# A sorted-neighbour graph layer: network products moved beside MAX8, four one-hots moved to GpSimd

## The edit

One slot of chunk 7, two of chunk 9 and one of chunk 11 are compared by GpSimd and not by VectorE. GpSimd takes its products of class 0 ahead of the node numbers, VectorE does less MAX8 work before class 0's network and more after it, and ITEMS has the coefficient products at other places. The multiplication of the output bias by the mask becomes eight instructions with a scalar operand each. The scatters of blocks 1 to 3 stay together, ahead of those of block 0.

```diff
-TOP_UNTIL = (11000, 20000, 20000, 23000, 25000, 27000, 33000)
+TOP_UNTIL = (11000, 14500, 22000, 26000, 29000, 32000, 35000)
...
-COEFS = [(TOP, a, b) for a, b in TOP_COEFS] + [(c.index, a, b) for c in KLASS for a, b in c.coef_chunks]
+COEFS = ([(TOP, a, b) for a, b in TOP_COEFS[:2]] + [(c.index, a, b) for c in KLASS[:3] for a, b in c.coef_chunks]
+         + [(TOP, a, b) for a, b in TOP_COEFS[2:]] + [(c.index, a, b) for c in KLASS[3:] for a, b in c.coef_chunks])
...
+BY_POOL = {7: 1, 9: 2, 11: 1}
...
-         *hots(1), *gathers(1), *rows(2), ("nodes", 0), ("counts", 2), *coefficients(TOP)[2:], *coefficients(0), *coefficients(1), *hots(2),
-         *rows(3), *gathers(2), ("counts", 3), *hots(3), *rows(4), *coefficients(2), *gathers(3), ("counts", 4), *hots(4),
-         *coefficients(3), *gathers(4), *coefficients(4), ("first", 0), ("sum", 1), ("sum", 2), ("sum", 3), ("itself", 0), ("sum", 4),
+         *hots(1), *gathers(1), *coefficients(0), *rows(2), ("nodes", 0), ("counts", 2),
+         *mixed(rows(3), coefficients(1) + hots(2)), *gathers(2), ("counts", 3), *mixed(rows(4), coefficients(2) + coefficients(TOP)[2:]),
+         *hots(3), *gathers(3), ("counts", 4), *hots(4),
+         *coefficients(3)[:1], ("first", 0), *coefficients(3)[1:], ("sum", 1), *gathers(4), ("itself", 0), *coefficients(4), ("sum", 2),
+         ("sum", 3), ("sum", 4),
...
+            def one_hots_by_pool(i):
+
+                k, a, b = CHUNKS[i]
+                c = KLASS[k]
+                to = homes[i].rearrange("p (t h n) -> p t h n", t=TILES, h=2)
+                made, end = made_slots(i), made_slots(i) - BY_ACT.get(i, 0)
+                pool.wait_ge(sorted_copied, (c.range + 1) * TILES)
+                if FREE_AFTER[i]:
+                    pool.wait_ge(gathered, FREE_AFTER[i])
+                for n in range(end - BY_POOL[i], end):
+                    last = pool.tensor_scalar(to[:, :, :, n * c.cols:(n + 1) * c.cols], key_t[:, :, :, c.first:c.end],
+                                              b - made + n - 0.5, None, ALU.is_equal)
+                last.then_inc(hot_by_pool, 1)
+
...
             counts_hot(1)
+            one_hots_by_pool(7)
+            pool.wait_ge(class_sorted, 1)
+            sum_class(0)
+            one_hots_by_pool(9)
...
-            steps.link(pool.tensor_tensor(rest[:, :, :], bc(bias2[:, :].unsqueeze(1), wide), bc(mask_at[:, :].unsqueeze(2), wide), ALU.mult))
+            for b in range(TILES):
+                steps.did(pool.tensor_scalar(rest[:, b, :], bias2[:, :], mask_at[:, b:b + 1], None, ALU.mult))
...
-            for n, ready in enumerate((1, 2, 3, 4, 5)):
-                pool.wait_ge(class_sorted, ready)
+            for n in range(1, len(KLASS)):
+                pool.wait_ge(class_sorted, n + 1)
                 sum_class(n)
-                if n + 3 < len(RANGES):
-                    counts_hot(n + 3)
+                if n == 1:
+                    one_hots_by_pool(11)
+                if n + 2 < len(RANGES):
+                    counts_hot(n + 2)
...
-                    for s in range(a, b - BY_ACT.get(i, 0)):
+                    mine = b - BY_ACT.get(i, 0) - BY_POOL.get(i, 0)
...
-                    if chunk_next[0] <= last:
+                    if chunk_next[0] <= last and n >= first_made:
                         make_one_hots(last, SLOTS_BETWEEN)
...
-            sort(1, LAST_CHUNK[2], 1)
+            sort(1, LAST_CHUNK[2], 1, 3)
...
-            make_one_hots(LAST_CHUNK[3], MOST_SLOTS)
+            make_one_hots(LAST_CHUNK[4], MOST_SLOTS)
             top8(TOP_UNTIL[4])
-            sort(3, LAST_CHUNK[4], 1)
-            make_one_hots(LAST_CHUNK[4], MOST_SLOTS)
+            sort(3, 0, 1)
...
-                pe.wait_ge(onehot_made, i + 1)
+                pe.wait_ge(onehot_made, i + 1 - sum(n <= i for n in ALL_BY_POOL))
+                if i in BY_POOL:
+                    pe.wait_ge(hot_by_pool, list(BY_POOL).index(i) + 1)
```

More of the change, by code:

```diff
@@ L268, in chunk_width @@
     return GROUP_WIDTH[a] if k == TOP else made_slots(i) * KLASS[k].cols
+ALL_BY_POOL = [i for i, n in BY_POOL.items() if n + BY_ACT.get(i, 0) == made_slots(i)]
 HOMES, FREE_AFTER, _used = {}, {}, []
@@ L309 @@
 ITEMS = [("own", 0), *rows(1, 0, 2), ("counts", 0), *gathers(TOP), *rows(1, 2), *coefficients(TOP)[:2], *gathers(0), ("counts", 1),
-         *hots(1), *gathers(1), *rows(2), ("nodes", 0), ("counts", 2), *coefficients(TOP)[2:], *coefficients(0), *coefficients(1), *hots(2),
-         *rows(3), *gathers(2), ("counts", 3), *hots(3), *rows(4), *coefficients(2), *gathers(3), ("counts", 4), *hots(4),
-         *coefficients(3), *gathers(4), *coefficients(4), ("first", 0), ("sum", 1), ("sum", 2), ("sum", 3), ("itself", 0), ("sum", 4),
+         *hots(1), *gathers(1), *coefficients(0), *rows(2), ("nodes", 0), ("counts", 2),
[3 more added lines that the diff above has]
+         ("sum", 3), ("sum", 4),
          ("output", 0), ("output", 1)]
+COEF_ITEMS = [i for kind, i in ITEMS if kind == "coefs"]
+assert COEF_ITEMS == list(range(len(COEFS)))
 ACT_CHUNKS = [i for kind, i in ITEMS if kind == "hot"]
@@ L440, in program @@
         mask_widened, mask_turned = sem("mask_widened"), sem("mask_turned")
-        peaks_set, hot_by_act = sem("peaks_set"), sem("hot_by_act")
+        peaks_set, hot_by_act, hot_by_pool = sem("peaks_set"), sem("hot_by_act"), sem("hot_by_pool")
         own_gathered, own_placed = sem("own_gathered"), sem("own_placed")
@@ L598, in _ @@
             pool.wait_ge(weights_loaded, 16 * 5)
-            steps.link(pool.tensor_tensor(rest[:, :, :], bc(bias2[:, :].unsqueeze(1), wide), bc(mask_at[:, :].unsqueeze(2), wide), ALU.mult))
+            for b in range(TILES):
+                steps.did(pool.tensor_scalar(rest[:, b, :], bias2[:, :], mask_at[:, b:b + 1], None, ALU.mult))
+            steps.wait()
             pool.wait_ge(x_gathered, 16 * len(LAST_BLOCKS))
@@ L861, in one_hots @@
                     to = homes[i].rearrange("p (t h n) -> p t h n", t=TILES, h=2)
-                    for s in range(a, b - BY_ACT.get(i, 0)):
+                    mine = b - BY_ACT.get(i, 0) - BY_POOL.get(i, 0)
+                    if mine == a:
+                        continue
+                    for s in range(a, mine):
                         yield i
@@ L880, in make_one_hots, with sort @@
                     slots -= 1
-            def sort(k, last, finds=0):
+            def sort(k, last, finds=0, first_made=0):
                 c = KLASS[k]
@@ L887, in sort @@
                     dve.wait_ge(own_placed, len(GROUPS) + 1)
-                for pairs in c.stages:
+                for n, pairs in enumerate(c.stages):
                     for op, apart_by, by, a, b, to, piece in pairs:
```

## The program it belongs to

```python
h = relu(layernorm(x))                      # per graph: 1024 nodes x 64 features
adj_ = where(eye, 1, adj)                   # 0/1 edges, self edge included
rem = drop every 2nd neighbour of nodes with more than 10; rem |= rem.T
nd = where(rem, 0, adj_) > 0
s = sort(where(nd[..., None], h[:, None], inf), axis=2)   # each feature over the node's neighbours
agg = sum over tau in (.25, .5, .75) of w * (s[lo] + frac * (s[hi] - s[lo]))  # quantiles at tau * (nv - 1)
y = (relu((h + agg) @ W1 + b1) @ W2 + b2) * mask
out = x + y
```

## The kernel as it stood

| what | value |
|---|---|
| time, median of 3 runs | 173.28 us |
| the profiled execution's own time | 175.13 us |
| span of its slowest core (core 1) | 173.4 us |
| spans of the other cores | 168.8 to 171.6 us |
| VectorE busy | 149.2 us (86%) |
| TensorE matmul busy | 131.2 us (76%) |
| ScalarE busy | 84.0 us (48%) |
| GpSimd busy | 58.5 us (34%) |
| chain that ended last: PE, DVE | 40%, 35% |

### One profiled run, no edit

One profiled execution on the slowest core, in us unless ns is written; L12 is line 12 of the kernel. 1 busy time (PEld: TensorE's weight loads), 2 busy tenths in 40 slices (PEclk: granted clock), 3 DMA queues, 4 the chain that ended last, 5 costly groups with the idle time before them and its releaser, 6 DMA issues.

```text
span 173.4 us, 4402 instructions; the slowest of 8 cores (168.8 to 173.4 us)
## 1 busy us (share of the span) xinstructions
PE 131.2 (76%) x1570; PEld 97.5 (56%) x1570; DVE 149.2 (86%) x731; ACT 84.0 (48%) x188; POOL 58.5 (34%) x132
## 2 busy tenths in 40 slices
PE   3859997469937999959999993799968859970120
PEld 1336764246635656749766983479657848960120
DVE  5758999795899996999999999999769979999710
ACT  2946799966541434850422953668179353030010
POOL 8395100001910090000200029950049044505883
PEclk9999999957995799996999997559999999996555
DMA  5996330000000000000000000000000000001231
GB/s 184 239 345 201 87 71 0 2 4 0 2 6 4 0 4 2 0 4 0 4 2 4 0 4 17 0 0 4 0 0 6 4 2 4 0 4 9 16 16 22
DMA packets 3849, 5.50 MB, mean 32 GB/s; under 512 B 2592, under 2 KB 2720, under 8 KB 3808
## 3 DMA queue, kind: packets, MB, share of 16 engines
q1 hardware_dynamic: 2240, 2.75, 5.6%
q10 hardware_dynamic: 592, 2.10, 4.0%
q0 software_dynamic: 992, 0.33, 2.3%
HBM read 4.92 MB, written 0.52 MB: 31 GB/s over the span
## 4 chain that ended last, share of the span: by engine, by line
PE 40%; DVE 35%; DMA 8%; ACT 7%; issue 5%; POOL 2%; ACTq 1%; DVEq 1%
PE pair L1214 17%; PE pair L1123 11%; DMA adj_in<-in_adj 8%; DVE found L929 6%; DVE early L931 6%; DVE early L890 4%; DVE perm L740 3%; PE pair L1237 3%; DVE early L713 2%; PE pair L1139 2%; DVE perm L707 2%; DVE perm L708 2%; ACT filled L1420 2%; PE pair L1204 2%; ACT coef L1473 1%
## 5 line engine op out<-in xcount | busy, mean ns | idle before, releaser
L890 DVE TENSOR_TENSOR early<-early 128x116 f32<-128x116 f32 (+14 forms) x130 | 39.0, 359 | 3.6 <-ACT early L1437 3.5
L1123 PE MATMUL pair<-perm,key 128*128 128x304 f16 (+3 forms) x256 | 31.2, 287 | 1.4 <-ACT key_t L1414 1.4
L1123 PEld LDWEIGHTS pair<-perm,key 128*128 128x128 f16 x256 | 25.0, 106 | 7.2 <-issue 2.5
L584 POOL TENSOR_SCALAR count_hot<-count,counted 128x96 f16<-128x96 f16 (+4 forms) x6 | 10.6, 1775 | 52.3 <-ACT count L1459 52.3
L1214 PE MATMUL pair<-adj_in,feat_hi 128*64 128x240 f16 (+7 forms) x144 | 21.7, 316 | 0.0
L1214 PE MATMUL pair<-adj_in,feat_lo 128*64 128x240 f16 (+7 forms) x144 | 21.6, 315 | 0.0
L929 DVE MAX8 found<-early 128x8 f32<-128x139 f32 (+22 forms) x155 | 18.8, 192 | 1.6 <-ACT early L1428 1.5
L931 DVE MATCH_REPLACE8 early<-found,early 128x89 f32<-128x89 f32 (+23 forms) x107 | 19.9, 196 | 0.0
L1420 ACT ACTIVATE filled<-key_t 128x304 f16<-128x304 f16 (+3 forms) x32 | 12.7, 396 | 3.0 <-PE pair L1139 1.8
L560 POOL TENSOR_TENSOR early<-early,coef 128x72 f32<-128x72 f32 (+11 forms) x17 | 12.2, 747 | 4.4 <-DVEq L898 4.4
L1414 ACT ACTIVATE key_t<-pair 128x304 f16<-128x304 f32 (+3 forms) x32 | 11.6, 363 | 4.2 <-PE pair L1123 3.5
(11 more groups left out here) (163 smaller groups left out, 282.1 us busy)
## 6 DMA issues: line engine op xcount, KB each, us to landing
adj_in<-in_adj SPq DMA_DIRECT2D x4, 512.0 KB, 8.6
adj_in<-in_adj ACTq DMA_DIRECT2D x4, 512.0 KB, 12.7
x_in<-in_x SPq DMA_DIRECT2D x1, 256.0 KB, 2.9
out<-in_x SPq DMA_DIRECT2D x1, 256.0 KB, 4.8
out<-centred,node_at POOLq DMA_INDIRECT x8
w<-in_L_gnn_W SPq DMA_DIRECT2D x3, 32.0 KB, 2.4
bias<-in_L_gnn_b SPq DMA_DIRECT2D x1, 32.0 KB, 4.2
x_in<-in_x,node_at POOLq DMA_INDIRECT x2
```

Source lines behind the costliest of these rows:

```text
L584: made = pool.tensor_scalar(count_hot[:, i, :, a:b], count[:, :, a:b], counted[:, i:i + 1], None, ALU.is_equal)
L890: step.did(dve.tensor_tensor(slots_of(side(k, to), c.cols, piece, by), slots_of(side(k, a), c.cols, piece), slots_of(side(k, b), c.cols, p ...
L1123: last = pe.matmul(sorted_ps[n % 2][:, 0:2 * (b - a)].rearrange("p (h j) -> p h j", h=2), key[:, t, m * P:(m + 1) * P], perm[:, t, :].rear ...
```

## Timing with the edit

Change in run time: +2.8%.

The changed kernel takes 178.26 us (median of 4 runs, 177.69 to 178.84) where the kernel before takes 173.48 us (172.81 to 174.13): ratio 1.0276, 95% interval 1.0223 to 1.0329. It is slower by 4.8 us.

The account below looks back on a forecast made before the run. VectorE was taken to bound the stretch from 110 to 120 us, with GpSimd's scatters queued at the end. Terms -2.8 - 2.5 - 1 + 2.5 + 1.8 = -2.0 us on 173.28 gave near 171.2; predicted 171.0 us, range 167.8 to 174.8.

Parts of the forecast that it names:

- the price of the contention: VectorE's networks beside GpSimd's four one-hots: estimated to be slowed by 2.5 us.
- The way to the other side: One-hots over 10 us each, gathers of chunks 9 and 11 wait, VectorE dry 3 to 4 us, networks slowed 4: about 176 us.
- GpSimd's own time: A one-hot of 1,856 elements on GpSimd: 6.6 us at best, perhaps 9 us beside a network, 26 to 36 us for four.
- The relief of VectorE: Four one-hots removed from VectorE, 0.58 us each alone and a little more beside GpSimd: about 2.8 us gained.
- The gather that waits for GpSimd: Gather of class 1's last chunk held up by some 3 us, which VectorE, still sorting class 0, should not feel.
- Products beside MAX8: Class 0's products run beside MAX8 and so spare VectorE's network: worth about 1 us.
- the waits for classes 2 and 3: VectorE's waits for gathered slots, 2.41 and 1.14 us: reordered coefficient products remove most, some 2.5 us.
- the larger share of MAX8 work ahead of blocks 1 to 3: MAX8 work allowed ahead of blocks 1 to 3 grows by about 1.8 us, so the scatters lose that much of the gain.

## Review

### Why the prediction was wrong

The forecast was 171.0 us, with 167.8 to 174.8 us as the range; measured were 178.26 us against 173.48 us, slower by 4.8 us. (The terms of the forecast add up to -2.0 us, which is 171.3 us; 171.0 us is a little below them.)

**The main cause: four network steps of VectorE stood still for GpSimd's one-hots.** With the four one-hots back on VectorE and all else of the change kept, the kernel took 170.97 us. With GpSimd repeating the four compares for nobody, on top of that, it took 181.16 us: 10.2 us for four instructions whose result nothing waits for. VectorE's 130 network steps took 34.8 us in the first of these, 43.8 us in the second and 43.9 us in the changed kernel. In the changed kernel's trace 9.0 of the 9.1 us sit in four single steps, one in each of GpSimd's one-hots: 1.76, 2.09, 3.94 and 3.61 us, where such steps take 0.43, 0.85, 0.85 and 0.31 us.

**The failed step is the price of the contention.** The prediction said that GpSimd's one-hots would slow VectorE's networks "by 2.5 us"; it was 9.1 us. It gave no row for the 2.5 us. The only contention that it read was between VectorE's steps and GpSimd's products: two 448-element steps had grown from 1.16 to 1.95 us. Products are short, about 0.9 us each (five took 4.39 us), and a step that meets one waits a little. A compare of 1,792 to 1,920 elements holds the way for up to 3.3 us, and the step that meets it waits for what is left of that. The way to the other side that the prediction named had networks slowed by 4 us and VectorE dry for 3 to 4 us behind late gathers, 176 us; slower by over 1% had a chance of 0.18. The first was still too small, and the second did not happen.

Why the four stalls differ in length can be read from their ends. The compares were recorded as ending at 90.55, 106.55, 111.37 and 138.26 us, and the four steps, less the time that such a step takes undisturbed, were free again at 89.02, 105.14, 109.95 and 136.68 us: 1.4 to 1.6 us ahead of the compare's recorded end each time. So the first two steps, which came 2.0 us after the compare had begun, lost 1.3 us, and the third, which came 0.2 us after it, lost 3.1 us. It held in the kernel that repeated the compares too: there a step came 2.5 us after the first compare had begun, and it and the next took 1.63 us together where two such steps take 0.82 us, a loss of 0.8 us. What the compare still does in the last 1.5 us is not shown.

The Trainium skill, "SBUF — State Buffer", section "Who interferes with whom", says that a VectorE instruction with two inputs in SBUF contends with a GpSimd instruction that reads SBUF, not with one that only writes it, and that whoever issues first blocks the other fully. This case agrees on what contends: with GpSimd's compares replaced by fills, the network took 35.2 us, as without them (34.8 us). On who came first the recorded times decide nothing: VectorE ran undisturbed for 4.5 us after the recorded start of the last compare, and its steps went on 1.4 to 1.6 us ahead of the recorded ends. The same section says that VectorE in its two-port modes, which a tensor_scalar such as the one-hot can enter, contends with GpSimd. VectorE's one-hots took 15.2 us beside the fills and 10.8 us without, which agrees; no row shows the mode that they ran in.

**GpSimd's own time was priced too high.** The prediction said 6.6 us at best and perhaps 9 us for one one-hot, scaled from one of 304 elements that took 1.08 us; three took 4.88, 4.72 and 4.75 us, and the one that VectorE pressed 9.34 us, 23.7 us in all where it had 26 to 36 us. VectorE was the bound and not GpSimd (VectorE was busy for 10.00 of 10 us from 100 to 110 us and again from 110 to 120 us), so what mattered was what VectorE loses in that time.

**The relief of VectorE was priced too high by 1 us.** Four one-hots were to give 2.8 us. The 33 one-hots left to VectorE took 14.77 us in the changed kernel, and its 37 took 16.54 us with the four back on it: 1.8 us.

**The gather that waits for GpSimd was expected at the wrong chunk, and cost nothing that shows.** The prediction had class 1's last chunk late by 3 us. It was chunk 11, of class 3, that made TensorE wait 5.4 us. VectorE had MAX8 and network work meanwhile and waited 0.5 us between 128 and 141 us. With only chunk 11's one-hot back on VectorE the kernel took 176.21 us, 2.05 us less, and the stall that went with it explains all of that (the network took 3.0 us less, and VectorE makes one more one-hot). And the kernel in which GpSimd repeats the compares for nobody, so that no gather waits for them, was not faster than the changed one (181.16 us); VectorE's one-hots made again there account for 1.8 us of the 2.9 us between the two, and the rest lies ahead of the first compare.

**The reordering was right in its direction and larger in size than forecast.** Products beside MAX8 (1 us), the waits for classes 2 and 3 (2.5 us) and the larger share of MAX8 work ahead of blocks 1 to 3 (against it, 1.8 us) made a gain of 1.7 us; with the one-hots on VectorE the kernel is 2.5 us faster than before (170.97 against 173.45 us, ratio 0.9832, 0.9785 to 0.9880). That the two are near is in part luck. The network fell by 4.2 us (39.0 to 34.8 us), where 1 us was forecast, and all 3.5 us of the waits ahead of classes 2 and 3 went. Much of that was given back by a wait that was not in the sum: ahead of the finish of blocks 1 to 3 VectorE waited 3.76 us for TensorE's second layer, where the kernel before did not wait.

```profile
151.59 1.24 DVE L986 SCALAR_TENSOR_TENSOR centred<-pair,mask_at,squares 128x64 f32<-128x64 f32 x6 [3.76 <-PE pair L1286]
```

I have not tried how the parts of the order share the 2.5 us.

The sum with what was measured in place of each term: -2.5 us for the order (forecast -1.7), -1.8 us for the one-hots taken from VectorE (forecast -2.8) and +9.1 us for the network (forecast +2.5), in all +4.8 us where the forecast had -2.0 us.

### What to carry to other kernels

Work for GpSimd is priced by what it does to VectorE, not by whether GpSimd is free: ask which VectorE instructions run beside it; here MAX8 felt nothing of a compare of 4.88 us, while a min or max over two operands in SBUF stood still for up to 3.3 us. So a compare on GpSimd costs VectorE nothing where VectorE has MAX8 work for its whole length; but what it pushes back on GpSimd can cost, and the kernel with one such compare was 1.95 us slower than without. A stall of this kind is counted as busy time of the waiting engine, so compare the longest duration of one form between two traces, not busy shares. And time two ideas apart: the order alone was a gain of 1.7%, which the one-hots on GpSimd turned into a loss of 2.8%.

### What the runs showed that I had not expected

GpSimd's compares and fills hold up different instructions of VectorE: with compares repeated on GpSimd the two-input network steps took 43.8 us and not 34.8 us, and with fills in their place the 16-bit one-hots took 15.2 us and not 10.8 us. Whether a compare holds up a one-hot as well is not shown: the only one-hots of VectorE beside a recorded compare are those of the rows below, and the network steps around them ran undisturbed too.

The blocking seems to go both ways, and the record of a GpSimd instruction does not say when it had its way. The one-hot of chunk 11 is recorded for 9.34 us, from 128.92 us, and for the first 4.5 us VectorE ran beside it as if alone:

```profile
131.02 1.16 DVE L922 TENSOR_TENSOR early<-early 128x448 f32<-128x448 f32 x2
132.09 0.66 DVE L901 TENSOR_SCALAR adj_in<-key_t 128x1920 f16<-128x1920 f16 x1
132.66 0.69 DVE L922 TENSOR_TENSOR early<-early 128x224 f32<-128x224 f32 x2
```

Only then came the step of 3.61 us. I read this as VectorE shutting GpSimd out first, by two-input steps and one-hots in close succession, and being shut out afterwards; nothing was tried on it. In the kernel with all one-hots on VectorE, at the same place of the program, a compare of 240 elements on GpSimd took 5.87 us, and 1.06 us in the changed kernel, where it comes later:

```profile
123.48 5.87 POOL L591 TENSOR_SCALAR count_hot<-count,counted 128x240 f16<-128x240 f16 x1
```
